# A state-space scan fused with three convolutions: GpSimd sums dt, halves of silu, another DMA order

**Trace summary.** The page is one execution under the profiler, slowest core; times in us unless marked ns, Lnnn a source line. Parts: engine busy times, 40 slices in busy tenths (PEclk is TensorE's granted clock), DMA queues, the critical chain, the costliest instruction groups (busy, mean ns, idle before and its releaser), DMA issues. The chain is left out here.

```text
span 1189.7 us, 19234 instructions; the slowest of 8 cores (1180.8 to 1189.7 us)
## 1 busy us (share of the span) xinstructions
PE 838.3 (70%) x6726; PEld 354.5 (30%) x6733; DVE 853.6 (72%) x941; ACT 775.6 (65%) x1710; POOL 719.0 (60%) x466
## 2 busy tenths in 40 slices
PE   0998646656557666766766676566467889999995
PEld 0443211211112112211221221122112347776773
DVE  4253159899999999999999999999999562222222
ACT  1256668777776777787678678777765239646176
POOL 5100149999998898899889888988998400000001
PEclk9999758888777788888888888887778989999998
DMA  6800186766876666667666676776666000000001
GB/s 149 168 1 1 49 182 152 170 154 155 186 169 150 161 153 154 155 158 174 156 156 160 152 157 141 166 174 156 155 156 128 19 5 3 3 2 2 2 3 55
DMA packets 45300, 136.60 MB, mean 115 GB/s; under 512 B 12728, under 2 KB 18738, under 8 KB 44946
## 3 DMA queue, kind: packets, MB, share of 16 engines
q1 hardware_dynamic: 45202, 135.36, 50.2%
HBM read 107.81 MB, written 16.11 MB: 104 GB/s over the span
## 5 line engine op out<-in xcount | busy, mean ns | idle before, releaser
L703 POOL TENSOR_TENSOR a_arena<-a_arena 128x896 f32<-128x896 f32 x223 | 433.9, 1958 | 70.5 <-PE k_bank L861 32.9
L1157 DVE TENSOR_TENSOR_SCAN a_arena<-k_pair,a_arena 128x898 f32<-128x898 f32 x224 | 447.3, 2012 | 8.2 <-ACT k_pair L1038 7.8
L1038 ACT ACTIVATE k_pair<-a_arena,a_a_neg 128x448 f32<-128x448 f32 x448 | 264.8, 623 | 95.1 <-DVE a_arena L1157 88.4
L847 PE MATMUL k_bank<-a_B,a_sel 96*128 96x448 bf16 x224 | 95.4, 426 | 232.0 <-DVE a_arena L1143 174.0
L1143 DVE TENSOR_TENSOR a_arena<-k_bank,a_arena 128x896 f32<-128x896 f32 x140 | 150.9, 1078 | 44.4 <-PE k_bank L847 26.0
L1220 POOL TENSOR_TENSOR a_arena<-a_BS,a_arena 128x896 f32<-128x896 f32 x84 | 151.9, 1808 | 15.1 <-ACT a_BS L1012 6.7
L1775 POOL TENSOR_TENSOR d_OUT<-d_OUT,d_X3BC 128x896 f32<-128x896 f32 x3 | 6.3, 2084 | 221.0 <-ACT d_OUT L1909 221.0
L861 PE MATMUL k_bank<-a_arena,k_ksel 128*32 128x448 f32 x896 | 129.2, 658 | 1.6 <-DVE a_arena L703 1.6
L847 PEld LDWEIGHTS k_bank<-a_B,a_sel 96*128 96x128 bf16 x224 | 23.5, 105 | 321.0 <-DVE a_arena L1143 207.6
L1782 PE MATMUL k_bank<-d_warm 128*128 128x448 bf16 (+1 forms) x263 | 91.4, 375 | 0.3 <-issue 0.2
L247 PE MATMUL k_bank<-a_arena 96*128 96x448 f32 x168 | 69.4, 569 | 31.2 <-DMA a_arena<-a_arena 31.2
(11 more groups left out here) (195 smaller groups left out, 1466.9 us busy)
## 6 DMA issues: line engine op xcount, KB each, us to landing
a_arena<-dd_scratch SPq DMA_DIRECT2D x112, 448.0 KB, 8.3
a_arena<-c_scratch SPq DMA_DIRECT2D x224, 224.0 KB, 5.9
dd_scratch<-a_arena SPq DMA_DIRECT2D x28, 448.0 KB, 2.5
a_arena<-a_XH SPq DMA_DIRECT2D x112, 56.0 KB, 8.1
a_arena<-a_arena SPq DMA_DIRECT2D x12, 232.0 KB, 12.1
a_arena<-a_arena SPq DMA_DIRECT2D x12, 174.0 KB, 15.1
a_arena<-cw_scratch SPq DMA_DIRECT2D x4, 392.0 KB, 8.0
c_scratch<-a_CR SPq DMA_DIRECT2D x28, 56.0 KB, 7.9
```

Source lines behind the costliest of these rows:

```text
L703: eng.tensor_tensor(HC[:, gu % 4, :, :], HS[:, gu % UNITS_M, :, 1:], CS[:, g % C_SLOTS, gu % HALF_UNITS, :].unsqueeze(1).to_broadcast([P, ...
L847: nc.tensor.matmul(BK[:, 0:T], sel[:, u, :], B3[:, k % 2, :], start=True, stop=True).then_inc(s_bsp, 1)
L1038: ins = nc.scalar.activation(decays(gu, dg), DDB[:, k % 2, br * DG + dg, 0, :], ACT.Exp, scale=a_neg[:, a:a + 1])
L1157: nc.vector.tensor_tensor_scan(h, pairs[gu % 2][:, DA_AT:DA_AT + DG * T1], b, 0.0, ALU.mult, ALU.add).then_inc(s_scan, 1)
```

**Starting point.**

- median of 3: 1190.58 us (1189.02 to 1191.71)
- profiled execution: 1191.45 us, span 1189.7 us (slowest core; others 1180.8 to 1188.5)
- busy in the span: VectorE 853.6 us (72%), TensorE 838.3 (70%), ScalarE 775.6 (65%), GpSimd 719.0 (60%)
- granted TensorE clock: 0.851 to 0.861 of full speed
- chunk loop: from about 161 to about 915 us of the span
- scans: 224 of 2012 ns on VectorE
- multiplies by C: 223 of 1958 ns on GpSimd

**Task.**

```python
x = x + L0_conv(_gn(x))          # 3x3, rank 4
x = x + L1_conv(_gn(x))          # two scans, below
x = x + L2_conv(_gn(x))          # depthwise 5x5
x = x + L3_conv(_gn(x))          # row and column sweeps
# in L1, for x1 and x2:
xz = x @ W_in.T;  xi, z = split(xz)
u  = silu(conv1d(xi) + conv_b)                  # d_inner 64
x_dbl = u @ W_x.T                               # dt (2), B (16), C (16)
dt = softplus(x_dbl[..., :2] @ W_dt.T + b_dt)
A  = -exp(A_log)
def step(h, inp):                               # over 3136 positions
    dt_t, B_t, C_t, u_t = inp
    dA = exp(dt_t[..., None] * A)
    h = dA * h + (dt_t * u_t)[..., None] * B_t[:, None, :]
    return h, einsum('bdn,bn->bd', h, C_t)
y = ys + u * D_skip
m = y * silu(z) @ W_out.T
```

**Change tried.** The sum of dt goes from VectorE (one operation with the maximum inside, at unit 0) to GpSimd at unit 7, and ScalarE applies the maximum as Relu. The denominators of silu take their 1.0 from a column in PSUM. Log and exp of silu are done per half, and the products wait per half. The DMA queue issues dt, then C, then inputs; the first spread of dt is split in two. Spreads of B for units 3, 5 and 6 move, as do GpSimd's product for unit 1, dt*u and the carried states, ScalarE's dt steps and a TensorE state sum. The projection's scaled rows stay in PSUM, with their addition one unit earlier.

```diff
-POOL_AT = {(0, 2): (0, POOL_UNITS[1]), (0, 4): (0, POOL_UNITS[2]), (0, 7): (1, POOL_UNITS[0])}
-SPREAD_AT = {0: ((0, 4), (0, 2)), 1: ((0, 3),), 2: ((0, 7),), 3: ((0, 5),), 4: ((0, 6),), 6: ((1, 0),), 7: ((1, 1),)}
+POOL_AT = {0: (0, POOL_UNITS[0]), 2: (0, POOL_UNITS[1]), 4: (0, POOL_UNITS[2])}
+SPREAD_AT = {0: ((0, 4), (0, 2)), 2: ((0, 7),), 6: ((1, 0),), 7: ((1, 1),)}
...
+    ones = bank[1][:, 511:512]
...
# sync: the first spread of dt in two halves, and the order
+            for quads in (((0, DG), (DG, QUADS)) if k == 0 else ((0, QUADS),)):
...
         for j in range(J):
-            load_xs(j + 4)
+            if j > 0:
+                store_dd(j + 1)
+                spread(j + 1)
             store_c(j + 1)
             spread_c(j + 1, 0)
             spread_c(j + 1, 1)
-            store_dd(j + 2)
-            spread(j + 2)
+            load_xs(j + 4)
...
# tensor
+                if u == 0:
+                    if j > 0:
+                        add_states(j * NG - 1)
                 if u == UZ_AT:
                     between.tensor_done(pe, j)
                     uz(j + 3)
                 if u == 1:
-                    if j > 0:
-                        add_states(j * NG - 1)
                     dt_proj(j + 2)
+                    spread_b(j * UNITS_M + 3)
                 if u == 2:
                     bc_proj(j + 1)
+                    spread_b(j * UNITS_M + 5)
                     out_proj(j - 1)
                 if u == 3:
                     skip_d(j)
+                    spread_b(j * UNITS_M + 6)
...
# scalar
-            nc.scalar.activation(SE, SE, ACT.Ln).then_inc(s_sl, 1)
+            nc.scalar.activation(SE[:, n, :], SE[:, n, :], ACT.Ln).then_inc(s_sl, 1)
...
-            nc.scalar.activation(SE, SE, ACT.Exp, scale=-1.0).then_inc(s_sg, 1)
+            nc.scalar.activation(SE[:, n, :], SE[:, n, :], ACT.Exp, scale=-1.0).then_inc(s_sg, 1)
...
-            nc.scalar.activation(XR[:, :], DTP[:, 0:T], ACT.Identity, bias=b_dt[:, 0:1]).then_inc(s_xr, 1)
+            nc.scalar.activation(XR[:, :], DTP[:, 0:T], ACT.Relu, bias=b_dt[:, 0:1]).then_inc(s_xr, 1)
...
                 if u == 0:
+                    silu_log(j + 2, 0)
+                    silu_log(j + 2, 1)
+                    silu_sigmoid(j + 2, 0)
                     copy_b(gu + 4)
-                    silu_log(j + 2)
-                    silu_sigmoid(j + 2)
+                    silu_sigmoid(j + 2, 1)
                 put_in(gu + 1)
                 decay(gu + 1)
+                if u == 1:
+                    dt_raw(j + 2)
...
# vector
-            v.wait_ge(s_sg, k + 1)
...
+                v.wait_ge(s_sg, 2 * k + n + 1)
...
-            nc.vector.tensor_scalar(SE, SE, EXP_MAX, 1.0, ALU.min, ALU.add).then_inc(s_q, 1)
+            flat = SE.rearrange("p n t -> p (n t)")
+            nc.vector.scalar_tensor_tensor(flat, flat, EXP_MAX, ones.to_broadcast([P, 2 * T]), ALU.min, ALU.add).then_inc(s_q, 1)
...
-            nc.vector.scalar_tensor_tensor(DD[:, 0, :], XR[:, :], 0.0, LL, ALU.max, ALU.add).then_inc(s_dt, 1)
...
# gpsimd
+        def dt_sum(k):
+            if k >= J:
+                return
+            pool.wait_ge(s_lc, k + 1)
+            pool.wait_ge(s_xr, k + 1)
+
+            ge(pool, s_dst, 16 * k)
+            nc.gpsimd.tensor_tensor(DD[:, 0, :], XR[:, :], LL, ALU.add).then_inc(s_dt, 1)
...
-                if u == 0:
+                if u == 1:
                     keep(j - 1, 1)
-                if u == 1:
-                    if j > 0:
-                        dtu(j + 1)
...
                 if u == 7:
                     log_full(j + 2)
-                if (0, u) in POOL_AT:
-                    ahead, unit = POOL_AT[0, u]
+                    dt_sum(j + 2)
+                if u in POOL_AT:
+                    ahead, unit = POOL_AT[u]
                     times_b((j + ahead) * UNITS_M + unit)
+                if u == 0 and j > 0:
+                    dtu(j + 1)
...
# projection, and its addition at unit 5
-        LV, T1 = RS, SQ
+        LV = RS
...
+        T1 = PR[:, 0:CHW]
```

More of the change, by code:

```diff
@@ L649, in scan_programs @@
     s_dt = M.sem("dt_ready")
+    s_one = M.sem("one_ready")
     s_dtu = M.sem("dtu_ready")
     s_rep = [M.sem(f"dt_spread{i}") for i in range(2)]
+    s_rep0 = [M.sem(f"first_dt_spread{i}") for i in range(2)]
     s_cst = M.sem("c_stored")
@@ L686, in rep_loaded, with first_half_loaded @@
     def rep_loaded(eng, k):
-        eng.wait_ge(s_rep[k % 2], REP * (k // 2 + 1))
+        if k == 0:
+            eng.wait_ge(s_rep0[0], REP)
+            eng.wait_ge(s_rep0[1], REP)
+        else:
+            eng.wait_ge(s_rep[k % 2], REP * ((k + 1) // 2))
+    def first_half_loaded(eng):
+        eng.wait_ge(s_rep0[0], REP)
     def decays(gu, dg):
@@ L751, in spread @@
             ge(sp, s_dbp, POOL_N * (k - 1))
-            for n in range(NB):
-                sp.dma_start(DDB[DB_ * n:DB_ * (n + 1), k % 2, :, :, :].rearrange("p q a t -> p q (a t)"),
-                             dd_dram[k % 2].rearrange("(q p) a t -> p q (a t)", p=DB_)).then_inc(s_rep[k % 2], 16)
+            for quads in (((0, DG), (DG, QUADS)) if k == 0 else ((0, QUADS),)):
+                for n in range(NB):
+                    lo, hi = quads
+                    sp.dma_start(DDB[DB_ * n:DB_ * (n + 1), k % 2, lo:hi, :, :].rearrange("p q a t -> p q (a t)"),
+                                 dd_dram[k % 2, DB_ * lo:DB_ * hi].rearrange("(q p) a t -> p q (a t)", p=DB_)
+                                 ).then_inc(s_rep0[lo // DG] if k == 0 else s_rep[k % 2], 16)
         for k in range(4):
@@ L919, in silu_exp, with silu_log @@
                 nc.scalar.activation(SE[:, n, :], UZ[n][:, 0:T], ACT.Exp, scale=-1.0, bias=minus_bias[:, n:n + 1]).then_inc(s_se, 1)
-        def silu_log(k):
+        def silu_log(k, n):
             if k >= J:
@@ L925, in silu_log, with silu_sigmoid @@
             act.wait_ge(s_q, k + 1)
-            nc.scalar.activation(SE, SE, ACT.Ln).then_inc(s_sl, 1)
-        def silu_sigmoid(k):
+            nc.scalar.activation(SE[:, n, :], SE[:, n, :], ACT.Ln).then_inc(s_sl, 1)
+        def silu_sigmoid(k, n):
             if k >= J:
                 return
-            act.wait_ge(s_sl, k + 1)
-            nc.scalar.activation(SE, SE, ACT.Exp, scale=-1.0).then_inc(s_sg, 1)
+            act.wait_ge(s_sl, 2 * k + n + 1)
+            nc.scalar.activation(SE[:, n, :], SE[:, n, :], ACT.Exp, scale=-1.0).then_inc(s_sg, 1)
         def dt_raw(k):
@@ L1030, in decay @@
             ng, br = u // BR, u % BR
-            if u == 0:
+            if gu == 0:
+                first_half_loaded(act)
+            if u == 0 and gu or gu == 1:
                 rep_loaded(act, k)
@@ L1042, in scalar @@
         silu_exp(0)
-        silu_log(0)
-        silu_sigmoid(0)
+        silu_log(0, 0)
+        silu_sigmoid(0, 0)
+        silu_log(0, 1)
+        silu_sigmoid(0, 1)
         dt_raw(0)
@@ L1054, in scalar @@
         silu_exp(1)
-        silu_log(1)
-        silu_sigmoid(1)
+        silu_log(1, 0)
+        silu_log(1, 1)
+        silu_sigmoid(1, 0)
+        silu_sigmoid(1, 1)
         dt_raw(1)
@@ L1069, in scalar @@
                 if u == 0:
+                    silu_log(j + 2, 0)
+                    silu_log(j + 2, 1)
+                    silu_sigmoid(j + 2, 0)
                     copy_b(gu + 4)
-                    silu_log(j + 2)
-                    silu_sigmoid(j + 2)
+                    silu_sigmoid(j + 2, 1)
                 put_in(gu + 1)
                 decay(gu + 1)
+                if u == 1:
+                    dt_raw(j + 2)
                 if u == 2:
                     copy_b(gu + 5)
[L1077 to L1080, removed]
+                    sp_exp(j + 2)
+                    c_copy(j + 1)
                     b_upper(j + 1)
-                    c_copy(j + 1)
                 if u == 3:
                     out_copy(j - 1)
-                    sp_exp(j + 2)
+                    sp_rounded(j + 2)
                 if u == 4:
-                    sp_rounded(j + 2)
                     b_middle(j + 1)
@@ L1096, in scalar @@
                     sp_log(j + 2)
+                if u == 7:
+                    copy_b(gu + 2)
         out_copy(J - 1)
@@ L1115, in silu_denominators @@
             v.wait_ge(s_se, 2 * k + 2)
-            nc.vector.tensor_scalar(SE, SE, EXP_MAX, 1.0, ALU.min, ALU.add).then_inc(s_q, 1)
[L1118 to L1123, removed]
-            nc.vector.scalar_tensor_tensor(DD[:, 0, :], XR[:, :], 0.0, LL, ALU.max, ALU.add).then_inc(s_dt, 1)
+            if k == 0:
+                nc.vector.memset(ones, 1.0).then_inc(s_one, 1)
+                v.wait_ge(s_one, 1)
+            flat = SE.rearrange("p n t -> p (n t)")
+            nc.vector.scalar_tensor_tensor(flat, flat, EXP_MAX, ones.to_broadcast([P, 2 * T]), ALU.min, ALU.add).then_inc(s_q, 1)
         def gate(k):
@@ L1138, in times_b @@
             k, br = gu // UNITS_M, gu % BR
-            if gu % UNITS_M == 0:
+            if gu == 0:
```

(13 more changed lines are left out.)

**Estimate beforehand.** VectorE was taken to bound the scan loop, with GpSimd next. Saving 1.05 us a chunk, 28 us in 27 chunks, and about 2 us from smaller parts gave 1,161 us, range 1,146 to 1,179.

**After the run.** The edit saved 4.3% of the run time.

The changed kernel took 1139.27 us (median of four, 1137.92 to 1139.95) against 1191.14 us for the kernel before (also a median of four): ratio 0.9566, 95% interval 0.9542 to 0.9590. The profiled execution took 1139.33 us, its span 1137.5 us on the slowest core (the others 1128.1 to 1137.5).

What follows compares the result with a forecast made beforehand.

Steps and rivals of the forecast that it cites:

- VectorE's sum of dt is mostly a wait for GpSimd: Scan loop: the sum, 1.85 us a chunk on VectorE, ends just after a GpSimd multiply, so most looks like waiting.
- It lies on the path: VectorE's sum of dt, 1.85 us a chunk: nothing else runs there then; silus and next scan stand behind it.
- GpSimd becomes the bound: Scan loop: GpSimd's load per chunk grows from 23.7 to 24.8 us, VectorE's falls from 25.1 to 23.2.
- Half of GpSimd's waits stay: GpSimd's multiplies by C wait some 2.4 us a chunk for TensorE and scans; half stays, period about 26.0 us.
- About 2 us for the split spread, the halves of silu and the spreads of B together: The split first spread, halves of silu and earlier spreads of B were put at about 2 us together.
- No gain from the denominators: Silu's denominators with an operand in PSUM do the same number of elements, so no gain was taken.
- The way to the other side: GpSimd is the real bound, waits stay whole, each chunk grows 1.13 us, 30 us in all: 1,221 us; slower 0.09.

**Why the forecast had the side right and the size wrong.**

The 52 us between the two profiled executions are 46 us in the chunk loop and 9.5 us in the start, less 3.6 us by which the slowest core of the changed kernel came later to its first denominators. The main cause of the 46 us: the sum of dt, mostly a wait, left VectorE, and the order of work on GpSimd at the turn of a chunk kept other waits from taking its place. The sum moved alone left 1187.08 us and the sum with the spreads of B (TensorE's copies of a row of B over the partitions) 1188.33. In that kernel TensorE waited 70.0 us for GpSimd's last multiply by C, between 300 and 850 us of the span, and VectorE 40.8 us for the spread behind it; the kernel before had 0.0 and 20.9 us. GpSimd's order and TensorE's earlier state sum on top of both gave 1170.78 us, with waits of 30.3 and 11.4 us.

The order also proved the dearest part to undo. With GpSimd's order alone put back (product for unit 1 ahead of the last multiply by C, carried states and dt*u at their old places) the changed kernel took 1171.25 us instead of 1139.27; TensorE's wait for that multiply rose from 7.4 to 37.2 us and VectorE's wait for the spread from 9.5 to 55.3 us. Undoing the sum's move cost 14 us, the spreads of B 11, silu by halves about 5, the denominators nothing measurable. These do not add up to the gain, since parts need each other. The 31 us from 1170.78 to 1139.27 came with what was left: silu by halves, the denominators, ScalarE's places for the dt steps, the DMA queue's order, the split spread and the projection's operand in PSUM. They were not separated; the trace shows VectorE's addition of the projection at 3.648 us in the mean without the last of them and 0.684 us with it.

- **VectorE's sum of dt is mostly a wait for GpSimd: right.** It took 0.596 us with one operand in PSUM and 1.618 us with both in SBUF at the same place, and the kernel 1135.61 against 1157.76 us. The Trainium skill, page "SBUF — State Buffer", section "Who interferes with whom", says that a VectorE instruction with two SBUF inputs contends with a GpSimd instruction that reads SBUF, and calls the port pair that they share an exclusive lock; the trace agrees with these durations.
- **"It lies on the path", and so its removal shortens each chunk: right only in part.** Put back in the finished kernel the sum cost 14 us. Moved alone it brought the median core of an execution from 1184.1 to 1167.6 us, but the slowest core, which is the metric, to 1187.08 us at the median; in the profiled execution that core's distance of gates even grew from 27.19 to 27.49 us. The sum's 37.0 us were gone from VectorE there between 300 and 850 us, and 39.4 us of new waits came in: 25.5 us more ahead of the products by B, most of it with no cause in the trace, and 13.9 us ahead of the silu products.
- **GpSimd becomes the bound: right.** It is busy 97.02 us of 100, VectorE 94.20; 0.970 x 25.49 = 24.7 us a chunk against the forecast of 24.8.
- **Half of GpSimd's waits stay, 1.2 us a chunk, period 26.0 us: the term that was mis-sized.** GpSimd's multiplies by C waited 48.1 us for TensorE and VectorE between 300 and 850 us, and wait 8.2 now: 0.4 us a chunk. This is the main step that failed. The mean period is 25.49 us, so 27 chunks save 46 us, not 28. The half had no row behind it: the diff moves many of the calls that these waits hang on, and the forecast left the waits as a share of the old ones. Added to the kernel before, the sum's move alone left 26.3 us of them, the spreads with it 39.7, and GpSimd's order on top 25.3; undone alone in the changed kernel, the sum's move brought back 38.3 in all and GpSimd's order 33.2. So no one part took them out.
- **About 2 us for the split spread, the halves of silu and the spreads of B together: too small.** Undoing the spreads cost 11 us, the halves about 5. The start, from the first denominators to the first gate (VectorE's one product with silu(z) in each chunk), went from 71.0 to 61.5 us, and of that the forecast had only the split spread. Most of that is the sum's move: alone it made the start 62.4 us, as the first sum of dt no longer stands behind the next chunk's denominators on VectorE.
- **No gain from the denominators: not contradicted.** With the old form the kernel took 1143.10 us, ratio to the kernel before 0.9571 against 0.9566; the intervals leave room for some 5 us either way.
- **The way to the other side, GpSimd's waits staying whole and each chunk 1.13 us longer, 1,221 us: did not come.** With the sum moved alone, without the new order, the waits of GpSimd's multiplies by C for TensorE and VectorE fell from 48.1 to 26.3 us; the slowest core's chunks grew by 0.30 us, and the shorter start made up for it: 1187.08 us.

**What to carry to other kernels.**

When an operation is moved off a full engine, look at what it is put in front of: in each in-order program at the turn of the loop, follow the first result that another engine waits for, and put that result first. A part of a reordering that brings nothing by itself can still be needed, so judge it by undoing it in the finished kernel as well as by adding it alone. Where the slowest core is the metric, look at the other cores too: a part can help most of them and hardly show. Beside a GpSimd that is nearly always busy, try to have one of two SBUF operands of a VectorE operation in PSUM; here that took the sum from 1.618 to 0.596 us.

**What the runs showed of the hardware.**

A VectorE operation with two SBUF operands did not get in after the GpSimd operation that held it up, but waited through three of them: 4.25 us at 525.48 in the kernel with GpSimd's new order and the old projection, where the same line takes 0.685 us at its shortest. So its cost grew as GpSimd's gaps closed: its median was 0.928 us in the kernel before and 4.228 us there. With one operand in PSUM it took 0.682 to 0.685 us in the changed kernel.

GpSimd's operations were longer too while VectorE had such operations: the longest multiply by C was 2.402 us in the kernel before and 1.973 us after, the copy of the carried states 0.345 us in the mean and 0.197 us after. That the contention is the reason is argued from these durations.

With the sum moved alone, the cores of one execution lay between 1149.9 us at a mean granted clock of 0.863 and 1187.2 us at 0.836; in the changed kernel they lay between 1128.1 and 1137.5 us, at 0.835 to 0.852. Two stretches of the longest core with the sum moved alone:

```profile
400.00:500.00 100.00, 74.17 (x324) 22.64 (x323) 79.17 (x61) 67.93 (x145) 84.02 (x57) 0.73 0.64 148
...
600.00:700.00 100.00, 66.63 (x326) 19.64 (x324) 91.36 (x71) 77.82 (x165) 92.87 (x62) 0.80 0.69 153
```

At a granted clock of 0.73 VectorE did 61 operations in 100 us, at 0.80 it did 71. Whether the lower clock makes VectorE wait, or both follow from something else, was not tried.
